# A feed-forward block's sixteen transpositions in two groups of eight, in place of four groups of four

### What is the reference?

```
P = einsum('bsd,dr->bsr', layernorm(x), U1)      # 512 -> 128
H = gelu(einsum('bsr,rf->bsf', P, V1) + b1)      # 128 -> 2048
Q = einsum('bsf,fr->bsr', H, U2)                 # 2048 -> 128
x = x + 0.5 * (einsum('bsr,rd->bsd', Q, V2) + b2)
```

### Which lines change?

`TURN_AT` becomes a table: behind step 10 the turns k = 0 and 1 follow each other, and behind step 13 the turns k = 2 and 3. ScalarE and VectorE empty the two banks of a group one after the other, at the step behind it. The turn that stood behind step 15 is gone from there. The waits inside the turns, the products and their order are as they were.

```diff
-    TURN_AT = (10, 12, 13, 15)
+    TURN_AT = {10: (0, 1), 13: (2, 3)}
...
 # ScalarE and VectorE (the same edit in both), in step j
-                    if ahead and j - 1 in TURN_AT:
-                        turn(n + 1, TURN_AT.index(j - 1))
+                    if ahead:
+                        for k in TURN_AT.get(j - 1, ()):
+                            turn(n + 1, k)
...
                 if ahead:
-                    turn(n + 1, KD - 1)
                     p_evac(n + 1)
...
 # TensorE, in step j
-                    if ahead and j in TURN_AT:
-                        turn(n + 1, TURN_AT.index(j))
+                    if ahead:
+                        for k in TURN_AT.get(j, ()):
+                            turn(n + 1, k)
```

More of the change, by code:

```diff
@@ L153, in ffn_phase @@
     O_AT = (2, 3, 5, 6)
-    assert NB % 2 == 0 and NB >= 6 and FT == 16 and KD == 4 and TURN_AT[-1] == FT - 1
+    assert NB % 2 == 0 and NB >= 6 and FT == 16 and KD == 4 and max(TURN_AT) + 1 < FT
     src = x_in.rearrange("(n p j) d -> n p j d", p=P, j=TILES)
```

### What does the profiler show before the change?

One profiled execution on the slowest core, in us unless ns is written; L12 is line 12 of the kernel. 1 busy time (PEld: TensorE's weight loads), 2 busy tenths in 40 slices (PEclk: granted clock), 3 DMA queues, 4 the chain that ended last, 5 costly groups with the idle time before them and its releaser, 6 DMA issues. The chain is left out here.

```text
span 2120.2 us, 37201 instructions
## 1 busy us (share of the span) xinstructions
PE 2046.8 (97%) x12096; PEld 1734.6 (82%) x12096; DVE 1656.7 (78%) x3159; ACT 1219.2 (58%) x2411; POOL 557.6 (26%) x657
## 2 busy tenths in 40 slices
PE   6999999997999999999999999999996999999998
PEld 4888888886888888888888888888875888888886
DVE  7777777775888888888888888888876777777775
ACT  5777777784444444343434444344433877778776
POOL 3221222211232323323232333323231221222211
PEclk9999999999999999999999999999996999999999
DMA  4211222124555555646455555646552111122111
GB/s 158 86 67 62 79 79 79 40 95 145 154 166 173 153 175 152 179 144 168 154 158 179 153 175 155 170 144 168 164 154 100 60 74 58 67 79 79 59 40 60
DMA packets 102158, 254.60 MB, mean 120 GB/s; under 512 B 10368, under 2 KB 19088, under 8 KB 90080
## 3 DMA queue, kind: packets, MB, share of 16 engines
q1 hardware_dynamic: 96608, 244.16, 37.0%
q10 hardware_dynamic: 5328, 9.52, 1.4%
q0 software_dynamic: 176, 0.34, 0.0%
HBM read 169.83 MB, written 84.15 MB: 120 GB/s over the span
## 5 line engine op out<-in xcount | busy, mean ns | idle before, releaser
L396 DVE TENSOR_TENSOR ffn_h_lo<-ffn_hb,ffn_h_hi 128x512 fp32r<-128x512 f32 x512 | 352.8, 689 | 150.2 <-ACT ffn_h_hi L316 144.0
L312 ACT ACTIVATE ffn_hb<-ffn_hb,w_b 128x512 f32<-128x512 f32 x512 | 338.7, 662 | 84.8 <-PE ffn_hb L431 69.4
L316 ACT ACTIVATE ffn_h_hi<-ffn_hb 128x512 fp32r<-128x512 f32 x512 | 307.1, 600 | 16.2
L826 ACT ACTIVATE cell_wt<-cell_wt,cell_cols 128x128 f32<-128x128 f32 x512 | 159.6, 391 | 116.3 <-DVE cell_wt L996 116.3
L1172 PE MATMUL cell_wb<-vo_hi,cell_xt_hi 128*128 128x512 f32 x384 | 158.0, 411 | 0.7 <-ACT cell_og L806 0.7
L736 POOL TENSOR_TENSOR cell_state_bd<-cell_state,w_head_mask 128x260 f32<-128x260 f32 x128 | 77.1, 624 | 308.2 <-DVE cell_state L1035 274.9
L1174 PE MATMUL cell_wb<-vo_lo,cell_xt_hi 128*128 128x512 f32 x384 | 150.9, 393 | 0.0
L1173 PE MATMUL cell_wb<-vo_hi,cell_xt_lo 128*128 128x512 f32 x384 | 150.1, 391 | 0.0
L276 POOL TENSOR_TENSOR ffn_xb<-x_first,w_b_half 128x512 f32<-128x512 f32 x64 | 86.7, 1384 | 231.2 <-DVE out_buffer L363 224.6
L276 POOL TENSOR_TENSOR ffn_xb<-ffn_x_odd,w_b_half 128x512 f32<-128x512 f32 x64 | 87.3, 1396 | 224.9 <-DVE out_buffer L363 224.9
L1289 PEld LDWEIGHTS cell_n_b<-cell_v,cell_a 128*128 128x128 f32 x1024 | 137.9, 196 | 9.8 <-DVE cell_a L1003 1.8
(11 more groups left out here) (194 smaller groups left out, 5904.8 us busy)
## 6 DMA issues: line engine op xcount, KB each, us to landing
cell_d_wide<-cell_d_scratch SPq DMA_DIRECT2D x32, 1024.0 KB, 5.2
cell_k_stack<-cell_k_scratch SPq DMA_DIRECT2D x96, 256.0 KB, 6.0
cell_q_stack<-cell_q_scratch SPq DMA_DIRECT2D x96, 256.0 KB, 8.2
x_after_ffn<-out_buffer SPq DMA_DIRECT2D x16, 1024.0 KB, 3.9
x_first<-x_after_ffn SPq DMA_DIRECT2D x32, 512.0 KB, 9.3
out_buffer<-x_after_ffn SPq DMA_DIRECT2D x32, 512.0 KB, 4.1
cell_q_scratch<-cell_q_parts SPq DMA_DIRECT2D x32, 512.0 KB, 2.8
cell_k_scratch<-cell_k_parts SPq DMA_DIRECT2D x32, 512.0 KB, 2.8
```

Of the source, the lines that this page charges most:

```text
L312: nc.scalar.activation(bank[:, :], bank[:, :], ACT.Gelu_apprx_tanh, bias=b1[:, j:j + 1]).then_inc(gelu_done, 1)
L316: nc.scalar.activation(h_hi[:, j % RING], bank[:, :], ACT.Copy).then_inc(h_hi_done, 1)
L396: nc.vector.tensor_tensor(h_lo[:, j % RING], h_bank[j % RING][:, :], as_f32(h_hi[:, j % RING]), ALU.subtract)\
L826: last = nc.scalar.activation(wt[:, g, j, c], wt[:, g, j, c], ACT.Exp, bias=cols[:, n.parity, c, r:r + 1])
```

### How long did it take before?

| what | value |
|---|---|
| median of 3 runs | 2124.51 us (2123.32 to 2124.94) |
| profiled execution, time | 2121.98 us |
| profiled execution, span | 2120.2 us |
| PE (TensorE matmul) busy | 2046.8 us, 97% |
| DVE (VectorE) busy | 1656.7 us, 78% |
| ACT (ScalarE) busy | 1219.2 us, 58% |
| L441, the transpositions: 512, mean 282 ns each | 79.8 us |

### What did the forecast say?

The prediction took TensorE to bound the kernel in the FFN stages. Over 30 blocks, 8.4 us of added wait less 3.3 us saved made it 5 us slower: 2129 us, range 2121.5 to 2135.

### Faster or slower?

Change in run time: +0.23%.

The changed kernel takes 2129.97 us (median of 11 runs, 2125.86 to 2130.65) against 2123.45 us for the kernel before (11 runs, 2122.82 to 2126.05). The ratio is 1.0023, 95% interval 1.0015 to 1.0032: about 5 us slower (the medians lie 6.5 us apart, the means 5.2). The profiled execution took 2130.18 us.

A forecast was written before the change was run, and what follows sets the result against it.

The forecast's parts named there:

- joining groups removes almost nothing: TensorE's transposition groups in an FFN block: a group costs 0.02 us beyond its transpositions, so two fewer give 0.04 per block.
- the P product gets its wait back: P product, now two tiles behind its last turn: its 0.46 us matmul gets back 0.07 us lost waiting for xt_lo.
- the second group waits 0.28 us: Turns k = 2 and 3 wait for the first group's banks: 0.28 us per block, 8.4 us over 30 blocks.
- the case that the prediction held likeliest: Whole kernel: slower by over 0.2%, chance 0.5.
- The named way to the other side: VectorE's statistics and low part a quarter microsecond earlier: wait vanishes, only the 3.3 us saving stays, about 2121 us.

### Why was the prediction right?

**Main cause.** The second group of eight needs both banks of the first group back, and VectorE gives them back too late, because a statistics instruction and the low part of tile 11 stand ahead of the two xt_lo (the instructions that empty the banks last). TensorE, the engine that sets the time, loses 0.35 us per block in the first FFN and 0.25 us in the second, about 9 us over 30 blocks. This is more than the 4 us or so that the change saves, and the kernel ends 0.23% slower (ratio 1.0023, 1.0015 to 1.0032), about 5 us. With the statistics instruction alone moved one step on, the wait vanished and the changed kernel took 2121.27 us, 0.16% faster than before; with the second group alone put one product (0.68 us) later it took 2120.60 us; with that group one product earlier, 2148.91 us. In the kernel with four groups, moving the statistics changed nothing (ratio 0.9996, 0.9986 to 1.0005). That low part starts late itself: VectorE stands idle for 0.84 us ahead of it, until ScalarE has made the high part of tile 11, whose H product stands behind the eight transpositions. What emptying the banks ahead of tile 11 would give was not tried.

**The step "joining groups removes almost nothing" held in the main.** The prediction read from the starts that a group costs 0.02 us beyond its transpositions, so that two groups fewer give 0.04 us per block. In the first FFN the trace gives 0.05: four groups take 1.42 us and lengthen the first product behind each by 0.41 in all (over the usual 0.68), two of eight without a wait take 1.58 and lengthen theirs by 0.20. In the second FFN it gives nothing that can be told from zero.

**The step "the P product gets its wait back" held in one FFN only.** The prediction took 0.07 us per block for both. The last of its four products was 0.08 us longer than it need be in the first FFN and 0.01 in the second; both are gone now that the P product stands two tiles behind its last turn.

**The step "the second group waits 0.28 us" was right in kind and in total, and off by stage.** The changed kernel loses 0.35 us per block in the first FFN and 0.25 in the second. The prediction placed the second xt_lo's end 5.65 us behind the first group's start (188.55 to about 194.2), and it was 5.64 in the first FFN and 5.65 in the second. For the handover from there to TensorE it took 0.10 us, and it was 0.06; it had the fifth transposition of the second group, the first into the second bank, due 5.47 us behind the first group's start (at 194.02), and without a wait it comes due after 5.41. These two errors cancel by luck: the wait of that transposition is 0.29 us in the first FFN. Two things were missing from the sum. First, TensorE does not go on at full pace after a wait: the second transposition behind it starts 0.165 us after the first and not 0.11. This happens at both waits of a block, but the first time it is hidden in the second wait (the fifth transposition starts 0.06 behind the second xt_lo's end in any case), so it adds 0.06 us per block, which makes 0.35. Second, in the second FFN each product takes 0.70 us and not 0.68. Six stand between the groups, and the second group comes due 0.10 us later (5.07 against 4.97 us behind the first, with no wait), while VectorE is done at the same time: there the wait is about 0.20 us, and with the 0.06 the loss comes near the 0.25 that the rows show.

**The term that was not foreseen is a gain.** With the wait taken away the block is 0.24 us shorter than before in the first FFN (29.23 to 28.99) and 0.02 in the second. Of the 0.24, the groups make 0.05 and the P product 0.08; the rest, some 0.11 us, comes from the products between and behind the groups, which took 0.68 to 0.70 us before and take 0.68 now. Three products in a row behind a group, their first matmuls, in the kernel before (0.69 and 0.70 us apart) and in the changed kernel with the statistics moved (0.68 apart):

```profile
189.69 0.40 PE L429 MATMUL ffn_qb<-ffn_h_hi,U_hi 128*128 128x512 f32 x1
...
190.38 0.39 PE L429 MATMUL ffn_hb<-ffn_p_hi,V_hi 128*128 128x512 f32 x1
...
191.08 0.40 PE L429 MATMUL ffn_qb<-ffn_h_hi,U_hi 128*128 128x512 f32 x1
```

```profile
189.19 0.39 PE L429 MATMUL ffn_qb<-ffn_h_hi,U_hi 128*128 128x512 f32 x1
...
189.87 0.39 PE L429 MATMUL ffn_hb<-ffn_p_hi,V_hi 128*128 128x512 f32 x1
...
190.55 0.39 PE L429 MATMUL ffn_qb<-ffn_h_hi,U_hi 128*128 128x512 f32 x1
```

Why they are shorter was not tried and stays open. So the gain over 30 blocks is 15 x 0.24 + 15 x 0.02 = 4 us, near the 3.3 us that were forecast, but nearly all of it is in one stage and nearly half of that stage's part is from a source that the prediction did not have. Its net figure, 5 us, is right partly by luck, because a larger loss (9 us for 8.4) and a larger gain (4 us for 3.3) cancel: per block the change adds 0.10 us in the first FFN and 0.24 in the second, where the prediction had 0.17 for both. And 0.23% is only just past the 0.2% of the case that the prediction held likeliest; the interval (0.15 to 0.32%) reaches below it.

**The named way to the other side was the right one.** The prediction said that if VectorE's work ran a quarter of a microsecond earlier, the wait would vanish and the time would be about 2121 us. Moving the statistics ended it 0.6 us earlier, the wait was gone, and the time was 2121.27 us.

The Trainium skill (Perfetto Trace Analysis, Matmuls) advises that independent groups of matmuls rotate through different PSUM banks, so that emptying one overlaps the next group's work. The change keeps both banks but fills them back to back, and so gives up a part of that overlap; these traces agree, with a loss of 0.35 us per block of the first FFN where the second group comes due 4.97 us behind the first, and none where it stands one product later, 5.65 us behind, with VectorE's work unchanged.

### What carries over to other kernels?

When work is joined into larger groups that share buffers, work out when the last buffer of the first group comes free and compare it with the start of the second: here 0.25 to 0.35 us lost per block outweighed every saving, and moving either side by 0.6 to 0.7 us turned the loss into a gain. On an engine whose listed times overlap, look for short waits in the distance between starts, or in the waits of the weight loads, and not in its idle time: here its busy time rose with the time that was lost. A stage that runs three per cent slower per product can have a smaller wait for the same schedule, so do the sum for each stage.

### What did the runs show of the hardware that was not expected?

- A wait of TensorE ahead of a transposition costs more than the wait: the next start follows after 0.165 us in place of 0.11, both times that a group waited; the second of them adds 0.06 us per block.
- In the first FFN with four groups, the three-matmul products between and behind the groups of four take 0.68 to 0.70 us, and elsewhere in the block 0.680. With two groups of eight and no wait all are 0.68 from the second product behind a group on (0.69 just ahead of a group). In the second FFN products take 0.70 us, but for the one behind a group, in every kernel here, at the same granted clock (1.00 in the windows of both). The cause of either was not tried and stays open.
